# Moving the residual rows of the gathered tiles from GpSimd's DMA queue to SyncE's

## The chip, the cores and the metric

One NeuronCore of one Trainium2 chip runs the whole kernel in one launch. The metric is the device time in microseconds (us) of that core. The kernel before took 825.56 us, the median of 3 runs (822.13 to 827.24).

## The reference

The input x is 32 rows of 64 tokens by 512 features. Two residual blocks follow one another:

```python
x = x + attn(einsum('bct,bcd->bdt', x, cond_w[itok_B_0_7]), Wq, bq, Wk, bk, Wv, bv, Wo)   # linear attention, 16 heads
x = x + ffn (einsum('bct,bcd->bdt', x, cond2_w[itok_B_1_198]), Wr, br, W1, W2)

def ffn(x):                       # 2048 tokens, 16 blocks (experts) of 128 hidden units
    prob = softmax(xf @ Wr.T + br)
    _, idx = top_k(prob, 4)       # each token keeps 4 of its 16 blocks
    h = gelu(einsum('nf,ibf->nib', xf, W1b)) * mask[:, :, None]
    return einsum('nib,fib->nf', h, W2b)
```

What matters here is the end of the second block: the output row of a token is its row after attention plus the sum of the rows that its four chosen experts give.

## The kernel before, in words

The 32 batch rows are worked in 4 groups of 8 (512 tokens). The attention of group g runs beside the preparation of the second block for group g-1. Results of attention, with the residual added, go to the DRAM tensor x1.

The second block treats the first three groups (12 tiles of 128 tokens, `NT = 12`) by sorting. GpSimd scatters each token's row four times into pages of 128 rows in DRAM (`xg_d`), each page belonging to one expert. There are 64 pages (`NS = 64`). The last phase then runs 17 steps of a loop over q, 4 pages in each:

* SyncE loads the pages, each turned by the DMA (`load_slots`, L503, one DMA_TRANSPOSE at L513), 12 to 15 pages ahead, and after these it stores the finished pages of the step to `y_d` (`store_slots`, L515, the DMA at L520).
* TensorE multiplies a page by its expert's two matrices (into PSUM tiles M and F), ScalarE and VectorE apply the activation and move the result out (`y_evict`, ACT L952 and DVE L1356). There are four buffers `yb` for such results, so an eviction of page t waits until page t-4 has landed in DRAM. PSUM has three tiles for them, so TensorE can run three pages ahead of the evictions.
* The fourth group is computed densely, all 16 experts under a mask. From step 5 on its products (into Q) stand between those of the pages. `finish_dense` (L1373) makes its four output tiles and SyncE stores them (`store_dense`, L522, the DMA at L525).
* The 12 tiles that were sorted come back by `gather(m)` on GpSimd (L620): four indirect DMAs (L631) fetch, for the 128 tokens of tile m, the rows of the four experts from `y_d`. A fifth, direct DMA (L633) fetches the tile's rows of x1. `combine(m)` on VectorE (L1378) adds the five and `store_sum(m)` on GpSimd (L635, the DMA at L637) writes the sum to the output. Tiles 0 to 3 may be gathered when 32 pages are stored, tiles 4 to 7 after 48, tiles 8 to 11 after all 64.

`cb` holds three sets of five buffers, so three tiles can be under way. All are parts of tiles that attention no longer uses. All instructions stand in an order written out by hand. GpSimd's is

```python
            gather(0)
            for m in range(1, NT):
                gather(m)
                store_sum(m - 1)
            store_sum(NT - 1)
```

so that gather m+1 stands behind the store of tile m-1, which waits for `summed` of that tile. A gather of tile m >= 3 waits too until the store of tile m-3 has landed (`out_st`). VectorE has `combine(q - 9)` at the end of step q for q >= 9, and after the loop

```python
            finish_dense(1)
            for p in range(2, NP):
                combine(NT - 8 + 2 * p)
                combine(NT - 7 + 2 * p)
                finish_dense(p)
```

In SyncE's order, a step q has first its four page loads (up to q = 12), then the four stores of the pages before.

## Time and profile before

| | |
|---|---|
| runs | 822.13, 825.56, 827.24 us |
| profiled execution | 810.35 us, of which the span of the trace 808.6 us |
| mean granted TensorE clock | 0.964 of full speed |
| TensorE busy | 727.5 us (90%) |
| VectorE, ScalarE, GpSimd busy | 439.4 (54%), 345.6 (43%), 211.4 us (26%) |
| DMA | 155.67 MB, mean 193 GB/s |
| queue q1 (SyncE) | 185732 packets, 97.04 MB |
| queue q0 (GpSimd) | 9600 packets, 31.46 MB |

The span begins with the first instruction in the trace and ends with the last. Shares are of the span. A transfer's time to landing runs from the start of the instruction that issues it until its semaphore is complete. In every row that follows, times are us from the start of the span. One gathered tile moves four times 256 KB by its indirect DMAs, and 256 KB each by its load of x1 and its store.

### The profile page before, as it was taken

Reading aid. Unit: us, or ns where it says so; the run is one execution under the profiler, and the core shown is the slowest. Engines: PE = TensorE matmul, PEld = TensorE weight load, DVE = VectorE, ACT = ScalarE, POOL = GpSimd, SP = SyncE. Lnnn points to the kernel's source line nnn. Section 1 sums busy time; section 2 is a strip of 40 time slices with the busy share of each in tenths; the row PEclk is TensorE's granted clock in tenths of the full one; section 3 lists DMA queues with packets and bytes.
Section 4 is the critical chain, followed back from the end, with each engine's and each line's share of the span. In section 5 each row is a group of like instructions: output and inputs, shape, how many; then the busy total and the mean of one; then the engine's idle time right before and its main releaser. Section 6 shows DMA issues by size and latency. Waiting matters only on the chain.

```text
span 808.6 us, 14130 instructions
## 1 busy us (share of the span) xinstructions
PE 727.5 (90%) x5105; PEld 387.0 (48%) x5105; DVE 439.4 (54%) x903; ACT 345.6 (43%) x602; POOL 211.4 (26%) x228
## 2 busy tenths in 40 slices
PE   7999999999889999988999997897968999979991
PEld 3444554445455444545544454453546554535540
DVE  3689976345876534587663246953123334535532
ACT  4579753336554333754533165531232334423100
POOL 3330222112146211313621130350100004407372
PEclk9999999999999999988999999998999999989996
DMA  6658999845279942536994077799999979997864
GB/s 223 228 171 299 227 258 291 286 159 122 55 152 181 244 145 106 113 66 159 186 206 145 28 220 119 153 246 204 169 201 243 262 163 244 250 270 251 290 210 155
DMA packets 209208, 155.67 MB, mean 193 GB/s; under 512 B 159732, under 2 KB 163828, under 8 KB 209140
## 3 DMA queue, kind: packets, MB, share of 16 engines
q1 hardware_dynamic: 185732, 97.04, 52.4%
q0 software_dynamic: 9600, 31.46, 13.1%
q10 hardware_dynamic: 13808, 26.25, 10.6%
q8 instruction: 43, 0.70, 0.4%
q14 instruction: 25, 0.20, 0.1%
HBM read 56.15 MB, written 61.87 MB: 146 GB/s over the span
## 4 chain that ended last, share of the span: by engine, by line
PE 52%; DVE 16%; DMA 13%; SPq 6%; issue 5%; ACT 4%; POOL 2%; ACTq 0%; POOLq 0%
PE Q L1426 29%; PE F L1426 13%; PE M L1426 10%; DMA mids<-att 5%; SPq L513 4%; DMA mids<-xres 4%; DVE sq L1076 2%; DVE e L1071 2%; ACT u L740 1%; DVE att L1090 1%; DVE att L1099 1%; POOL mids L631 1%; DMA x_dram<-xres 1%; DMA kvf<-sk 1%; DMA mids<-in_wk_dram 1%
## 5 line engine op out<-in xcount | busy, mean ns | idle before, releaser
L1426 PE MATMUL Q<-hT,wa 128*128 128x512 f16 x960 | 228.4, 389 | 0.0
L1426 PE MATMUL Q<-wb,mids 128*128 128x512 f16 x768 | 177.6, 382 | 4.7 <-DMA mids<-xres 3.1
L1426 PEld LDWEIGHTS Q<-hT,wa 128*128 128x128 f16 x960 | 91.2, 100 | 104.7 <-issue 14.5
L1426 PEld LDWEIGHTS Q<-wb,mids 128*128 128x128 f16 x768 | 71.9, 99 | 87.7 <-DMA mids<-xres 3.7
L1426 PE MATMUL F<-wkv,hT 128*128 128x512 f16 x384 | 86.7, 379 | 1.8 <-DVE hT L1024 1.1
L569 POOL TENSOR_TENSOR xs<-xin,xs 128x512 f16<-128x512 f32 x28 | 33.1, 1182 | 174.9 <-ACT cws L676 174.9
L1426 PE MATMUL M<-kv,sq 128*128 128x129 f16 x768 | 56.3, 225 | 24.2 <-DVE sq L1076 19.2
L739 ACT ACTIVATE e<-Q,bq 128x512 f32<-128x512 f32 x64 | 43.9, 687 | 77.0 <-PE Q L1426 59.2
L1071 DVE SCALAR_TENSOR_TENSOR e<-e,u 128x512 f32<-128x512 f32 x64 | 45.6, 712 | 52.7 <-ACT u L740 52.5
L631 POOL DMA_INDIRECT mids<-y_dram,slot x40 | 39.7, 992 | 117.2 <-DMA y_dram<-vs 105.9
L1426 PEld LDWEIGHTS M<-kv,sq 128*128 128x128 f16 x768 | 49.7, 100 | 41.8 <-DVE sq L1076 23.2
L1426 PEld LDWEIGHTS F<-wkv,hT 128*128 128x128 f16 x384 | 36.7, 98 | 45.9 <-DVE hT L1024 1.4
L575 POOL TENSOR_TENSOR sk<-kvf,sk 128x512 f16<-128x512 f32 x16 | 19.2, 1199 | 144.7 <-ACT sk L719 144.7
L1064 DVE TENSOR_TENSOR kv<-F,kv 128x258 f16<-128x258 f32 x48 | 19.6, 425 | 63.5 <-ACT kv L732 63.5
L746 ACT ACTIVATE sq<-e 128x512 f16<-128x512 f32 x64 | 49.7, 777 | 2.1 <-PE M L1426 2.1
L1076 DVE TENSOR_TENSOR sq<-e,sq 128x512 f16<-128x512 f32 x64 | 47.9, 749 | 1.1 <-ACT sq L746 1.1
L756 ACT ACTIVATE att<-att 128x512 f16<-128x512 f32 x43 | 26.7, 621 | 44.7 <-DMA mids<-att 35.2
L1099 DVE TENSOR_TENSOR att<-att 128x512 f16<-128x512 f32 x43 | 32.0, 745 | 24.8 <-ACT att L756 24.7
L1090 DVE TENSOR_TENSOR att<-M,rden 128x512 f32<-128x512 f32 x64 | 44.2, 691 | 2.2
L732 ACT ACTIVATE kv<-F 128x258 f16<-128x258 f32 x48 | 17.4, 382 | 62.3 <-PE F L1426 61.3
L740 ACT ACTIVATE u<-Q,bq 128x512 f32<-128x512 f32 x64 | 43.5, 680 | 0.0
L587 POOL DMA_INDIRECT xg_dram<-kvf,slot x24 | 26.7, 1114 | 61.6 <-DVE slot L1203 45.5
(173 smaller groups left out, 999.3 us busy)
## 6 DMA issues: line engine op xcount, KB each, us to landing
xg_dram<-rows SPq DMA_DIRECT2D x64, 256.0 KB, 3.4
e<-in_w_dram ACTq DMA_DIRECT2D x16, 512.0 KB
ws_dram<-u ACTq DMA_DIRECT2D x16, 512.0 KB, 3.0
y_dram<-sk SPq DMA_DIRECT2D x32, 256.0 KB, 3.7
y_dram<-vs SPq DMA_DIRECT2D x32, 256.0 KB, 3.1
xin<-in_x_dram SPq DMA_DIRECT2D x16, 256.0 KB, 3.0
mids<-in_wq_dram SPq DMA_DIRECT2D x4, 1024.0 KB, 8.3
mids<-in_wo_dram SPq DMA_DIRECT2D x4, 1024.0 KB, 5.1
```

What stands on the lines that cost most here:

```text
L513: sp.dma_start_transpose(xT[t % NX], xg_d[128 * t:128 * t + 128, :]).then_inc(x_ld[t % NX], 16)
L569: pool.tensor_tensor(xs[:, s, 1, :], x1k[p] if (layer, g) == (1, GS) else xin[:, s, :], xs[:, s, 0, :], ALU.subtract)
L587: pool.indirect_dma_start(xg_d, bass.IndirectOffsetOnAxis(ap=slot[:, m, k:k + 1], axis=0), turned_rows[p], None).then_inc(scat[p], 16)
L631: pool.indirect_dma_start(cb[c][k], None, y_d[0:2048 * (m // NP + 2), :], bass.IndirectOffsetOnAxis(ap=slot[:, m, k:k + 1], axis=0)).then_ ...
L739: nc.scalar.activation(e[:, s, :], Q[s][:], ACT.Exp, bias=bq[:, h:h + 1], scale=1.0 / WS)
L740: nc.scalar.activation(u[:, s, :], Q[s][:], ACT.Identity, bias=bq1[:, h:h + 1], scale=1.0 / WS).then_inc(q_free[s], 1)
L746: nc.scalar.activation(sq[:, (h // GQ) % 2, 0, :, h % GQ // 2, :, h % 2], e[:, h % 2, :].rearrange("p (b s) -> p b s", b=GB), ACT.Copy).th ...
L1071: nc.vector.scalar_tensor_tensor(out=e[:, s, :], in0=e[:, s, :], scalar=1.0, in1=u[:, s, :], op0=ALU.min, op1=ALU.max).then_inc(e_ready, 1)
L1076: nc.vector.tensor_tensor(sq[:, (h // GQ) % 2, 1, :, h % GQ // 2, :, h % 2], e[:, h % 2, :].rearrange("p (b s) -> p b s", b=GB), sq[:, (h ...
L1090: nc.vector.tensor_tensor(att[:, n % 2, :, :].rearrange("p (b a) d -> p a b d", a=2), Mq[:, :, 0:2 * DV].rearrange("p a (b d) -> p a b d", ...
L1099: nc.vector.tensor_tensor(a16[:, 1, :, :], att[:, s, :, :], a16[:, 0, :, :], ALU.subtract).then_inc(att_lo, 1)
L1426: last = nc.tensor.matmul(out, lhs(a), rhs(b), start=(k == 0 and q == 0), stop=(k == n - 1 and q == len(PASSES) - 1))
```

## The change

The fifth buffer of each set in `cb` goes. Six buffers `rb` for the x1 rows take its place: three are the old fifth ones, three are new (the two bias tiles of attention and the second half of `xres`). Each has its own semaphores `r_in` (loaded) and `out_st` (stored). SyncE gets the loads of the x1 rows and the stores of the sums: loads 0 and 1 at the end of step 7, load q-6 at the end of every step q >= 8, and the store of tile q-10 in step q >= 10, behind that step's page loads and ahead of its page stores. The rest stands after the loop, between the stores of the dense tiles. GpSimd is left with the gathers. The gather of tile m >= 3 no longer waits for a store to have landed but for the sum of tile m-3.

```diff
-NX, NY, NC = 16, 3, 3
+NX, NY, NC, NR = 16, 3, 3, 6
...
+        rb = (midf[:, 6, :], midf[:, 13, :], xres[:, 0, :], bk1[:], bv[:], xres[:, 1, :])
...
+            def load_sum(m):
+
+                b = m % NR
+                if m >= NR:
+                    sp.wait_ge(out_st[b], 16 * (m // NR))
+                elif b == 2:
+                    sp.wait_ge(q_free[0], (SQ_ // 2) * NG + 1)
+                elif b == NR - 1:
+                    sp.wait_ge(q_free[1], (SQ_ // 2) * NG + 1)
+                sp.dma_start(rb[b], x1_d[2 * m:2 * m + 2, :, :].rearrange("b c t -> (b c) t")).then_inc(r_in[b], 16)
+
+            def store_sum(m):
+                sp.wait_ge(summed, m + 1)
+                sp.dma_start(out_d[2 * m:2 * m + 2, :, :].rearrange("b c t -> (b c) t"), rb[m % NR])\
+                    .then_inc(out_st[m % NR], 16)
...
                     for t in range(4 * q + NX - 4, 4 * q + NX):
                         load_slots(t)
+                if q >= 10:
+                    store_sum(q - 10)
                 if q:
                     for t in range(4 * q - 4, 4 * q):
                         store_slots(t)
-            for p in range(NP):
+                if q == 7:
+                    load_sum(0)
+                    load_sum(1)
+                if q >= 8:
+                    load_sum(q - 6)
+            load_sum(NT - 1)
+            store_dense(0)
+            store_sum(NT - 5)
+            store_dense(1)
+            for p in range(2, NP):
+                store_sum(NT - 8 + 2 * p)
+                store_sum(NT - 7 + 2 * p)
                 store_dense(p)
...
                 if m >= NC:
-                    pool.wait_ge(out_st[c], 16 * (m // NC))
+                    pool.wait_ge(summed, m - NC + 1)
                 for k in range(TOPK):
                     pool.indirect_dma_start(cb[c][k], None, y_d[0:2048 * (m // NP + 2), :],
                                             bass.IndirectOffsetOnAxis(ap=slot[:, m, k:k + 1], axis=0)).then_inc(got[c], 16)
-                pool.dma_start(cb[c][4], x1_d[2 * m:2 * m + 2, :, :].rearrange("b c t -> (b c) t")).then_inc(got[c], 16)
-
-            def store_sum(m):
-                pool.wait_ge(summed, m + 1)
-                pool.dma_start(out_d[2 * m:2 * m + 2, :, :].rearrange("b c t -> (b c) t"), cb[m % NC][4])\
-                    .then_inc(out_st[m % NC], 16)
-
-            gather(0)
-            for m in range(1, NT):
+
+            for m in range(NT):
                 gather(m)
-                store_sum(m - 1)
-            store_sum(NT - 1)
...
-                a, b, c, d, x = cb[m % NC]
-                dve.wait_ge(got[m % NC], 80 * (m // NC + 1))
+                a, b, c, d = cb[m % NC]
+                x = rb[m % NR]
+                dve.wait_ge(got[m % NC], 64 * (m // NC + 1))
...
                 dve.wait_ge(sum_own, 3 * m + 3)
+                dve.wait_ge(r_in[m % NR], 16 * (m // NR + 1))
                 nc.vector.tensor_tensor(x, x, a, ALU.add).then_inc(summed, 1)
```

## Rows read from the trace of the kernel before

**Rows 1.** Chain of waits, the end: start, us, and what the time went to.

```profile
765.65 2.81 DMA y_dram<-vs
...
787.56 5.46 DMA mids<-x_dram
```

**Rows 2.** Timeline of GpSimd, tiles 8 to 11: start, us, instruction, idle before and its end.

```profile
769.32 1.00 POOL L631 DMA_INDIRECT mids<-y_dram,slot  x1 [7.25 <-DMA y_dram<-vs]
...
774.11 0.59 POOL L633 DMA_DIRECT2D xres<-x_dram  x1
...
775.57 1.00 POOL L631 DMA_INDIRECT mids<-y_dram,slot  x1 [0.30 <-issue]
...
780.75 0.60 POOL L633 DMA_DIRECT2D mids<-x_dram  x1
...
782.56 0.99 POOL L631 DMA_INDIRECT mids<-y_dram,slot  x1 [0.30 <-issue]
...
789.04 1.01 POOL L631 DMA_INDIRECT mids<-y_dram,slot  x1 [0.30 <-issue]
...
792.88 0.95 POOL L631 DMA_INDIRECT xs<-y_dram,slot  x1 [0.30 <-issue]
```

**Rows 3.** Timeline of VectorE, the last tile and the last dense tile.

```profile
797.82 0.69 DVE L1382 TENSOR_TENSOR mids<-mids 128x512 f32<-128x512 f32 x1 [2.03 <-DMA xres<-x_dram]
...
800.49 0.68 DVE L1375 SCALAR_TENSOR_TENSOR att<-Q,att 128x512 f32<-128x512 f32 x1
```

**Rows 4.** Timeline of VectorE, steps 9 to 12: dense mask (L1365), last add of tile 0 (L1387).

```profile
684.32 0.69 DVE L1365 TENSOR_TENSOR xin<-xin,F 128x512 f32<-128x512 f32 x1 [1.75 <-ACT xin L964]
...
686.97 0.69 DVE L1387 TENSOR_TENSOR mids<-mids 128x512 f32<-128x512 f32 x1
...
708.71 0.69 DVE L1365 TENSOR_TENSOR xin<-xin,F 128x512 f32<-128x512 f32 x1 [1.11 <-ACT xin L964]
...
727.68 0.69 DVE L1365 TENSOR_TENSOR xin<-xin,F 128x512 f32<-128x512 f32 x1 [4.56 <-ACT xin L964]
```

**Rows 5.** Timeline of ScalarE: evictions of pages 40 and 44.

```profile
703.12 0.60 ACT L952 ACTIVATE sk<-M 128x512 f32<-128x512 f32 x1 [1.39 <-DMA y_dram<-sk]
...
719.36 0.60 ACT L952 ACTIVATE sk<-M 128x512 f32<-128x512 f32 x1 [5.43 <-DMA y_dram<-sk]
```

**Rows 6.** Busy time in one stretch: PE, PEld, DVE, ACT, POOL, granted clock, DMA share, GB/s.

```profile
718.00:726.00 8.00, 5.91 (x14) 1.93 (x15) 2.58 (x4) 2.81 (x5) 0.00 (x0) 0.60 1.03 236
```

**Rows 7.** Timeline of SyncE's queue: the page loads of steps 8, 10 and 11.

```profile
657.96 5.35 SPq L513 DMA_TRANSPOSE mids<-xg_dram  x4
...
682.35 12.70 SPq L513 DMA_TRANSPOSE sq<-xg_dram  x4
...
697.28 17.34 SPq L513 DMA_TRANSPOSE sq<-xg_dram  x4
```

**Rows 8.** L631 by itself, 769 to 794 us: the indirect DMAs of tiles 8 to 11.

```profile
DMA to landing us min/median/max: 3.5/3.7/4.5
```

**Rows 9.** L631 by itself, 673 to 683 us: the indirect DMAs of tiles 0 and 1.

```profile
DMA to landing us min/median/max: 6.1/6.5/6.9
```

**Rows 10.** L525 by itself, whole span: SyncE's stores of the dense tiles.

```profile
DMA to landing us min/median/max: 2.6/2.7/3.9
```

**Rows 11.** Timelines, step 16: last add of tile 6 (VectorE), first eviction after it (ScalarE).

```profile
760.50 0.69 DVE L1387 TENSOR_TENSOR mids<-mids 128x512 f32<-128x512 f32 x1
...
762.99 0.60 ACT L952 ACTIVATE sk<-F 128x512 f32<-128x512 f32 x1 [5.29 <-PE F L1426]
```

**Rows 12.** DMA queues, 682.35 to 714.6 us: packets, MB, share of 16 engines.

```profile
q1 hardware_dynamic: 7802, 3.75, 60.6%
q0 software_dynamic: 1516, 4.92, 50.6%
```

**Rows 13.** Timeline of GpSimd: first gathers of tiles 0 and 3.

```profile
673.05 1.00 POOL L631 DMA_INDIRECT mids<-y_dram,slot  x1 [82.18 <-DMA y_dram<-vs]
...
701.03 0.99 POOL L631 DMA_INDIRECT mids<-y_dram,slot  x1 [0.30 <-DMA y_dram<-sk]
```

More of the change, by code:

```diff
@@ L183, in adaln_attn_ffn @@
         hd = wb
-        cb = ((midf[:, 1, :], midf[:, 2, :], midf[:, 3, :], midf[:, 5, :], midf[:, 6, :]),
-              (midf[:, 7, :], midf[:, 9, :], midf[:, 10, :], midf[:, 11, :], midf[:, 13, :]),
-              (midf[:, 14, :], midf[:, 15, :], xsf[:, 0, :], xsf[:, 1, :], xres[:, 0, :]))
+        cb = ((midf[:, 1, :], midf[:, 2, :], midf[:, 3, :], midf[:, 5, :]),
+              (midf[:, 7, :], midf[:, 9, :], midf[:, 10, :], midf[:, 11, :]),
+              (midf[:, 14, :], midf[:, 15, :], xsf[:, 0, :], xsf[:, 1, :]))
+        rb = (midf[:, 6, :], midf[:, 13, :], xres[:, 0, :], bk1[:], bv[:], xres[:, 1, :])
         xg_d = nc.dram_tensor("xg_dram", [ROWS, 2 * T], F16, kind="Internal").ap()
@@ L271, in adaln_attn_ffn @@
         summed = sem("summed")
-        out_st = [sem(f"out_st{i}") for i in range(NC)]
+        r_in = [sem(f"r_in{i}") for i in range(NR)]
+        out_st = [sem(f"out_st{i}") for i in range(NR)]
         maskT_ps = sem("maskT_ps")
@@ L537, in _ @@
                         store_slots(t)
-            for p in range(NP):
+                if q == 7:
[10 more added lines that the diff above has]
+                store_sum(NT - 7 + 2 * p)
                 store_dense(p)
             sp.wait_ge(fin_st, 16 * NP)
-            for c in range(NC):
-                sp.wait_ge(out_st[c], 16 * (NT // NC))
+            for q in out_st:
+                sp.wait_ge(q, 16 * (NT // NR))
         @block.gpsimd
@@ L626, in gather @@
                     pool.wait_ge(o_free, NP * NG + 1)
-                    pool.wait_ge(q_free[0], (SQ_ // 2) * NG + 1)
                 if m >= NC:
-                    pool.wait_ge(out_st[c], 16 * (m // NC))
+                    pool.wait_ge(summed, m - NC + 1)
                 for k in range(TOPK):
```

## The prediction

> **What bounds the kernel now.** I read the chain of waits first, from its end backwards, then GpSimd's timeline beside VectorE's there, then the steps of the last phase, looking for the one that is longer than its neighbours. Two stretches can be touched by the change.
>
> The first is the tail. The last page of the experts is stored at 765.65 and takes 2.81 us to land [rows 1]; from then on the chain is GpSimd's: gathers of tiles 8 to 11 in a row [rows 2], the x1 load of tile 10, which takes 5.46 us and ends a wait of VectorE [rows 1], the sum of tile 11, which starts at 797.82 when its x1 rows have come, and the last dense tile at 800.49 behind it [rows 3]. TensorE is no part of it. So the tail, from 768.5 to 808.6, is 40.1 us of one serial queue on GpSimd.
>
> The second is steps 9 to 12. The dense mask operation comes at 684.32 and again two steps later at 708.71, so a step takes 12.2 us; the next one takes 18.97, to 727.68 [rows 4]. Against 12.2 that is a loss of 6.8 us. It is made by the queue of SyncE: the eviction of page 40 waited 1.39 us for the store of an earlier page, and that of page 44 waited 5.43 [rows 5]. The wait is followed by a stretch at a mean granted clock of 0.60, part of it at the lower level of 1.2 GHz, after TensorE had idled [rows 6], which with the wait makes up the 6.8. The stores were late because they stand behind the page loads: four of these take 5.35 us to issue when GpSimd moves nothing, but 12.70 and 17.34 us beside its gathers [rows 7].
>
> **The tail, part by part.** On GpSimd the change takes away, between one gather and the next, one x1 load, one wait for a sum and one output store. A tile's gather proper ends 0.30 us after its x1 load starts (that is the gap before any next issue, [rows 2]). The next gather could then start at 774.41, 781.05 and 787.86 and starts at 775.57, 782.56 and 789.04: 1.16 + 1.51 + 1.18 = 3.85 us saved over tiles 8 to 10, loads, stores and waits together. The start of the gathers at 769.32 hangs on the landing of page 63 and is not moved by this. The last indirect DMA so starts at 792.88 - 3.85 = 789.03. It lands 3.7 us later at the median of its neighbours, 4.5 at most [rows 8]: 792.7 to 793.5. The x1 rows of tile 11 were issued by SyncE long before (its queue is empty after the last page store), so the sum starts at 792.7 and not at 797.82: **5.1 us** earlier. The longer landing makes it 4.3. If three gathers in flight landed as slowly as those of tiles 0 and 1, 6.5 us [rows 9], it would be 2.3. The high end is 5.4, with the shortest landing of 3.5. I take 5.1, since the landing row is of this very stretch.
>
> The new wait is for the sum of tile m-3. For tile 11 that is tile 8, whose four rows have landed by 777 or so, while the gather of 11 is due at 785: nothing. Behind the last sum, SyncE now issues two stores where it issued one and GpSimd the other. Both land in about 2.7 us [rows 10], and the second one still waits for the dense tile, which comes 0.6 us after the sum: nothing, at most 0.3 for the first issue. VectorE does the same adds.
>
> **SyncE's queue, part by part.** It gets 12 loads and 12 stores. None of the waits should hold what is queued behind: the store of tile q-10 waits for a sum that VectorE made in the step before. The margin is smallest in step 16, where the sum of tile 6 is ready at 761.2 and the first page is evicted at 762.99 [rows 11]; 1.8 us of cover. If it went, all four page stores of the step, and with them the tail, would be late by the excess. The x1 loads are six steps ahead of their use, and loads from tile 6 on wait for a store of two steps earlier: nothing. The issue time itself lies in SyncE's idle time, except in steps 10 and 11.
>
> **Steps 9 to 12.** What is moved lessens the traffic there. Between 682.35 and 714.6 GpSimd's queue carried 4.92 MB [rows 12], which is 19 of its transfers of 0.26 MB: the gathers of tiles 2 and 3, three x1 loads, three stores and what was in flight of tile 1's gather. The two groups of page loads took 12.70 + 17.34 - 2 x 5.35 = 19.3 us more than undisturbed [rows 7]: 3.9 us per MB, as if the page loads stood still while the other queue moved. After the change two loads and two stores are left in that stretch, on SyncE's own queue, of the six: 0.5 MB less, or 2.0 us. That is the least that bytes alone give. But the gathers also come earlier. The gather of tile 3 started at 701.03 [rows 13], held by the stores before it; now it needs only the sum of tile 0, ready at 687.7 [rows 4], and it follows the gather of tile 2 directly, at about 688. So the page loads of step 10 stand beside two gathers and those of step 11 beside none. The wait of 5.43 for the latter, and the low clock after it, go: 6.8 us. In their place the eviction of page 40 is later by the gather of tile 3, 1.05 MB x 3.9 = 4.1 us, less one 0.26 MB transfer that has left this step, 1.0: 3.1 us. Net **3.7 us** saved. The ends are 2.0 (bytes alone) and 6.8 (the slack of four buffers swallows the rest); I take 3.7 because it is built on the order of issue, near the lower end because every gather still passes beside page loads.
>
> The rows show why the queues disturb each other so: in this stretch SyncE's queue moved 7802 packets of 480 bytes in the mean and GpSimd's 1516 of 3.2 KB [rows 12]. The Trainium skill ("DMA: Bandwidth & Descriptors", section "Queues, rings and completion order") says that each DMA engine serves its queues in turn, a packet at a time; the slow page loads agree with it.
>
> **Sum.** 5.1 + 3.7 = 8.8 us. The profiled execution took 808.6 us of span, 1.75 more in all; it lies 15.2 us under the median of the runs shown, which I take as an offset that both kernels have. The span after would be 799.8, and the time 825.56 - 8.8 = **816.8 us**.
>
> **The rivals.** *Tail alone.* The same bytes pass through the same engines beside the same page loads, so the stall of steps 11 and 12 only moves; 5.1 is left, span 803.5, time 820.5. For it: of 4.9 MB 4.4 remain. Against it: the gaps between gathers close and the load of step 11 is alone. The Trainium skill (same page, "Issuing engines are not separate DMA queues") says just this, that issuing from another engine saves only the sequencer's issue time; in the tail the trace agrees, since what is counted there is issue time and waits. Chance 0.22.
>
> *Slow landing.* The change does not do what it says, because three gathers in flight land at 6.5 us each [rows 9]; the depth is then worth only 2.3 us and the stall stays: span 806.3, time 823.3. Against it, the tail has no page loads. Chance 0.06.
>
> *The stall grows* (the other side). Gathers 0 to 3 run from 673 to 693 without a pause. The page stores of step 9 sit in SyncE's queue behind page loads, and if they land only when the fourth gather has landed, at 693.1 + 6.5 = 699.6, the eviction of page 36, due at about 690, is 9.5 us late; with a spell at low clock (the 1.4 that 6.8 has over 5.43) 10.9. If the old stall of 6.8 comes all the same, the tail's 5.1 is outweighed: +5.8, span 814.4, time 831.4. It decides from the point at which more than 5.1 us of new wait stand ahead of evictions in steps 10 to 12. For it: a gather every 5.1 us is 205 GB/s. Against it: the queues take turns and the first two gathers ran back to back already, without a wait before step 11. Chance 0.14, half of it under 1%.
>
> **The numbers.** My forecast has 0.58, with times from 812 to 819. No-change measurements differ by about 1%, 8.3 us here. Of the 0.58, 0.40 lies beyond that and 0.18 within, the forecast being skewed to the larger gain of 11.9 (5.1 + 6.8, time 813.7). The tail alone and slow landing are within, as is half of the growing stall. So faster 0.40, within 1% 0.53, slower 0.07. The range goes from 811 (813.7 less the 3 us by which runs of before differ) to 825, which takes in tail alone and slow landing and leaves out the growing stall.
>
> **What would show it.** The tail: gathers of tiles 8 to 11 start 5.1 to 5.5 us apart and the last sum begins 24 us after the first of them instead of 28.5. Steps 9 to 12: the gather of tile 3 at 688, page loads of step 11 in under 8 us, the wait of page 44 gone and that of page 40 at 3 to 4 us; the steps from 684 to 728 together about 40 us instead of 43.4. It would be wrong if a wait for a page store appears in step 10, if SyncE waits for a sum ahead of page stores, or if the landing of the last gathers goes above 4.5 us.

## The result and the profile after

The changed kernel takes 805.5 us, the median of 10 runs (788.73 to 816.0), beside 821.15 us (808.19 to 827.24, 10 runs) of the kernel before on the same chip; the ratio is 0.975, with a 95% interval from 0.965 to 0.985. It is faster, and by more than forecast: 15.7 us between the medians where 8.8 was predicted, and 805.5 lies outside the range from 811 to 825. Executions of one kernel spread over 20 to 35 us, so the ratio, which compares only those within 1.5% of the fastest of each kernel, moves between sets of runs (0.975, 0.979 and 0.992 in three sets). Where a few us matter I use the mean of all runs: 817.7 before (102 runs in six sets, standard error 0.7), 804.2 after (29 runs in four, 1.1). The difference is 13.5 us with a standard error of 1.3, and 11.9 between the medians of the same runs; "give or take" means one standard error from here on. Where the ratio and the mean of a variant disagree, both are given, and what only one of them shows is not called shown.

The profiled execution took 797.16 us, its span 795.4, against 810.35 and 808.6. The timeline of GpSimd in the tail answers to [rows 2]. There are only gathers now, and the issue of each indirect DMA follows the last one by 1.25 us or a little more:

```profile
764.62 1.06 POOL L661 DMA_INDIRECT mids<-y_dram,slot  x1 [17.76 <-DMA y_dram<-vs]
...
769.72 0.94 POOL L661 DMA_INDIRECT mids<-y_dram,slot  x1 [0.30 <-issue]
...
775.23 1.15 POOL L661 DMA_INDIRECT mids<-y_dram,slot  x1 [0.30 <-issue]
...
780.42 1.10 POOL L661 DMA_INDIRECT mids<-y_dram,slot  x1 [0.31 <-issue]
...
784.78 1.02 POOL L661 DMA_INDIRECT xs<-y_dram,slot  x1 [0.30 <-issue]
```

VectorE's last sum, which answers to [rows 3], is now ended by the gather itself and not by an x1 load:

```profile
789.52 0.69 DVE L1404 TENSOR_TENSOR mids<-mids 128x512 f32<-128x512 f32 x1 [3.81 <-DMA xs<-y_dram,slot]
```

It starts 24.9 us after the first gather of tile 8, before 797.82 - 769.32 = 28.5. From its start to the end of the span there are 5.9 us, where there were 10.8. In the page loop SyncE's queue shows the stretch of [rows 7], with the loads of x1 (L538) and the output stores (L542) between page loads and page stores:

```profile
679.91 13.86 SPq L515 DMA_TRANSPOSE sq<-xg_dram  x4
693.82 0.58 SPq L542 DMA_DIRECT2D out_dram<-mids  x1
...
696.92 1.30 SPq L538 DMA_DIRECT2D bv<-x_dram  x1
698.26 10.98 SPq L515 DMA_TRANSPOSE sq<-xg_dram  x4
```

The page loads of step 10 are slower than before (13.86 against 12.70), those of step 11 faster (10.98 against 17.34). The waits of ScalarE, as in [rows 5], have become one, a step earlier, and it is no shorter:

```profile
704.23 0.60 ACT L973 ACTIVATE sk<-M 128x512 f32<-128x512 f32 x1 [5.81 <-DMA y_dram<-sk]
```

The mask operations, as in [rows 4], stand at 681.00 and 723.78. That is 42.8 us for what took 43.4. So of the 13.2 us between the two spans, 3.6 + 4.9 lie in the tail, 0.7 in the time from the last page store to the gather of tile 8, and 0.6 in steps 9 to 12. Nearly all of the remaining 3.4 was there before step 9, most of it in code that the change does not touch: the first page store (L520, L522) stood at 601.1 and now at 597.6.

### The profile page after: what moved, and what is told of

Same layout as the page of the kernel before. It is cut to its first block, busy times and chain, and to the rows that moved or that the text cites. A ratio compares the mean times of both kernels' runs of the same rounds, so it can differ in the third digit from the quotient of the medians.

```text
span 795.4 us, 14142 instructions
## 1 busy us (share of the span) xinstructions
PE 723.4 (91%) x5105; PEld 386.2 (49%) x5105; DVE 439.7 (55%) x903; ACT 345.3 (43%) x602; POOL 198.6 (25%) x204
## 3 DMA queue, kind: packets, MB, share of 16 engines
q10 hardware_dynamic: 13808, 26.25, 10.8%
## 4 chain that ended last, share of the span: by engine, by line
PE 54%; DVE 15%; DMA 12%; SPq 7%; issue 5%; ACT 4%; POOL 2%; ACTq 1%; POOLq 0%; DVEq 0%
PE Q L1449 30%; PE F L1449 14%; PE M L1449 10%; DMA mids<-xres 4%; SPq L515 4%; DMA y_dram<-sk 2%; DVE sq L1097 2%; DMA mids<-att 2%; DVE e L1092 2%; ACT u L761 1%; POOL mids L661 1%; DVE att L1111 1%; DMA kvf<-sk 1%; DVE att L1120 1%; DMA x_dram<-xres 1%
## 5 line engine op out<-in xcount | busy, mean ns | idle before, releaser
L1449 PE MATMUL Q<-hT,wa 128*128 128x512 f16 x960 | 226.1, 386 | 0.0
L1449 PE MATMUL M<-kv,sq 128*128 128x129 f16 x768 | 57.3, 228 | 26.2 <-DVE sq L1097 19.5
L600 POOL TENSOR_TENSOR xs<-xin,xs 128x512 f16<-128x512 f32 x28 | 33.3, 1188 | 174.0 <-ACT cws L697 174.0
L1449 PEld LDWEIGHTS M<-kv,sq 128*128 128x128 f16 x768 | 50.7, 101 | 44.0 <-DVE sq L1097 23.7
L753 ACT ACTIVATE kv<-F 128x258 f16<-128x258 f32 x48 | 17.4, 382 | 61.9 <-PE F L1449 60.9
```

The source lines that it names most:

```text
L600: pool.tensor_tensor(xs[:, s, 1, :], x1k[p] if (layer, g) == (1, GS) else xin[:, s, :], xs[:, s, 0, :], ALU.subtract)
L1449: last = nc.tensor.matmul(out, lhs(a), rhs(b), start=(k == 0 and q == 0), stop=(k == n - 1 and q == len(PASSES) - 1))
```

## The experiments

For each trace I read three stretches. **A** is the start of the first page store. **B** runs from the first mask operation of step 9 to that of step 12 (684.32 to 727.68 in the first trace of before). **C** runs from the end of the last page store's issue to the end of the span. The recorded expectations call B "mask 8 to mask 14". Undisturbed, B is three steps of 12.2 us, 36.6. "Mean" is that of the runs, beside the mean of the kernel before in the same set. The ratio, with its 95% interval, is the one explained above.

| kernel | mean (runs) | before, beside it | ratio | A | B | C |
|---|---|---|---|---|---|---|
| before, first trace | 819.4 (10) | | | 601.1 | 43.4 | 42.6 |
| before, three more traces | 818.3 (6), 816.3 (1), 802.6 (1) | 817.7, 816.7, 816.7 | 1.012 (0.996 to 1.027) for the six | 593.7, 596.0, 597.9 | 42.9, 53.8, 37.0 | 43.3, 43.2, 43.3 |
| changed, first trace | 803.8 (10) | 819.4 | 0.975 (0.965 to 0.985) | 597.6 | 42.8 | 33.5 |
| changed, again | 801.6 (6) | 817.9 | 0.979 (0.974 to 0.984) | 597.6 | 45.7 | 32.2 |
| changed, third | 805.0 (12) | 818.3 | 0.992 (0.987 to 0.997) | 601.7 | 46.0 | 33.8 |
| changed, fourth trace | 813.2 (1) | 816.7 | | 612.7 | 45.4 | 32.4 |
| before, last store on SyncE | 813.5 (12) | 817.9 | none | 594.8 | 37.4 | 38.0 |
| changed, last store on GpSimd | 811.3 (6) | 817.9 | 0.989 (0.984 to 0.993) | 607.9 | 47.8 | 39.6 |
| changed, six page buffers | 804.8 (6) | 817.9 | 0.974 (0.967 to 0.981) | 613.0 | 36.6 | 33.3 |
| before, no early gathers | 808.6 (12) | 817.7 | 0.998 (0.994 to 1.003) | 601.7 | 37.3 | 44.1 |
| changed, no early gathers | 794.7 (6) | 817.7 | 0.981 (0.970 to 0.992) | 595.9 | 36.6 | 33.4 |
| changed, gathers two deep | 797.3 (6) | 816.4 | 0.976 (0.969 to 0.982) | 599.0 | 37.8 | 33.9 |
| changed, page stores on ScalarE | 808.5 (12) | 816.4 | 0.993 (0.989 to 0.997) | 604.0 | 52.4 | 32.6 |
| before, page stores on ScalarE | 825.3 (6) | 816.4 | 1.015 (1.008 to 1.023) | 591.6 | 60.9 | 42.5 |
| x1 loads alone on SyncE | 809.4 (12) | 817.7 | 0.996 (0.990 to 1.003) | 602.6 | 36.9 | 42.6 |
| output stores alone on SyncE | 809.5 (12) | 818.3 | 0.999 (0.993 to 1.005) | 600.2 | 54.9 | 34.6 |
| changed, two early gathers | 797.5 (6) and 798.9 (6) | 818.3, 816.7 | 0.988 (0.980 to 0.995), 0.983 (0.973 to 0.992) | 598.6, 601.8 | 36.6, 36.8 | 33.6, 34.6 |

### The same kernels again

The changed kernel, unedited, beside the kernel before:

> The changed kernel once more, beside the kernel before on the same chip, to tell what belongs to the change from what differs between executions. Step 1 of the page loop stood at 597.6 us in its first trace and at 601.1 in the one of before, though no instruction ahead of it was changed. Theory 'execution' : these 3.6 us are chance; the time from the first page store to the end of the span (197.8 us after, 207.5 before) comes out again within 2 us, while the time up to it varies by several us, and the ratio of the fast runs is 0.980 to 0.992. Theory 'change': the part ahead of step 1 is again about 3.6 us shorter than before, and the ratio stays at 0.975 or lower.

Ratio 0.979 (0.974 to 0.984). A is 597.6 again, but the kernel before gave 593.7 in its second trace, so the 3.4 us of the first pair do not belong to the change: A varies by 19 us over the traces in which SyncE issues the page stores (593.7 to 613.0), in code that these kernels share. From the first page store on, the changed kernel took 199.8 us. The theory "execution" holds; its ratio was a little too high.

> The kernel before once more, against itself: what two sets of runs of one kernel differ by, and a second trace of it. Expected: a ratio of 0.995 to 1.005. The page store wait in steps 10 to 12 is the part that is open: in its first trace it cost 6.8 us, but the experiment that only moved the last store, the same up to there, had no such wait at all (37.4 us from the step 9 to the step 12 mask, where 36.6 is undisturbed). Theory 'chance': the stall differs between executions of one kernel and comes out anywhere from 0 to 11 us here. Rival 'fixed': 42.5 to 44.5 us again, and the 37.4 has another cause.

Ratio to itself 1.012 (0.996 to 1.027), which shows how wide a set of six runs is. B came out at 42.9, from other waits than in the first trace (2.77 us for a store in step 11, 1.74 for the next); "chance" was expected to spread wider, and the further traces below show that it does.

> The changed kernel a third time, to compare the two other runs of this call with it on the same chip. Expected: 0.978 to 0.984 of the kernel before; a wait of 5 to 8 us for a page store in step 11, 42 to 46 us from mask 8 to mask 14, last sum 23.5 to 25 us after the gather of tile 8 and 5.9 us before the end.

Ratio 0.992 (0.987 to 0.997), the weakest of the three sets. B 46.0 with a wait of 8.72 us, last sum 25.2 us after the gather of tile 8 and 5.9 before the end, as expected.

### Where the end comes from: the last store's queue

The output store of tile 11 alone, moved in the kernel before:

```diff
-            store_sum(NT - 1)                   # GpSimd
...
+            sp.wait_ge(summed, NT)              # SyncE, ahead of store_dense(NP - 1)
+            sp.dma_start(out_d[2 * NT - 2:2 * NT, :, :].rearrange("b c t -> (b c) t"), cb[(NT - 1) % NC][4])\
+                .then_inc(last_st, 16)
```

> The kernel before, with one edit: the output store of tile 11 is issued by SyncE, ahead of the last dense store. Theory 'drain': GpSimd's closing drain of 7.5 us, which starts when its last DMA has been issued, is what ended the kernel before, 4.6 us after the last data had landed. Its last DMA is then the store of tile 10, about 4.8 us earlier, so the span ends at about 804.2 to 804.5 instead of 808.6, that is 4 us less from the start of the last sum to the end (6.5 instead of 10.8). Rival 'landing': the end is set by the landing of the last stores and a fixed closing time, the same for any queue: 10.5 to 10.8 us from the start of the last sum to the end, no gain.

And moved back in the changed kernel, where GpSimd issues it after all gathers:

```diff
-                store_sum(NT - 7 + 2 * p)       # SyncE, for p = NP - 1
...
+            pool.wait_ge(summed, NT)            # GpSimd, behind the gathers
+            pool.dma_start(out_d[2 * NT - 2:2 * NT, :, :].rearrange("b c t -> (b c) t"), rb[(NT - 1) % NR])\
+                .then_inc(last_st, 16)
```

> The changed kernel, with one edit: the output store of tile 11 is issued by GpSimd again. Theory 'drain': GpSimd's drain starts after that store, 3.6 us after the start of the last sum, and takes 7.5 us, so that the end comes 10.8 to 11.2 us after the start of the last sum instead of 5.9: 5 us slower than the changed kernel. Rival 'landing': 5.9 to 6.2 us, no difference.

From the start of the last sum to the end: 5.9 us in the first (before 10.8) and 11.9 in the second (changed 5.9). The closing instructions of GpSimd and SyncE, all recorded at the line of the block that holds the whole program (L70), show why. Columns: queue, instruction, shortest/median/longest in ns, first and last start in us. In the kernel before:

```profile
L70 POOLq DRAIN  x1: 7508/7508/7508, 800.8 to 800.8; - x1
L70 SPq DRAIN  x1: 7/7/7, 804.0 to 804.0; - x1
L70 SPq EVENT_SEMAPHORE  x1: 17/17/17, 808.5 to 808.5; - x1
```

In the changed kernel:

```profile
L70 POOLq DRAIN  x1: 16238/16238/16238, 777.5 to 777.5; - x1
L70 SPq DRAIN  x1: 7/7/7, 795.2 to 795.2; - x1
```

With the last store on GpSimd again:

```profile
L70 POOLq DRAIN  x1: 8628/8628/8628, 807.7 to 807.7; - x1
L70 SPq DRAIN  x1: 7/7/7, 811.0 to 811.0; - x1
```

SyncE, which waits for all output to have landed, was done at 804.0 in the kernel before. GpSimd's drain went on to 808.3, 6.9 us past the end of its last DMA's issue at 801.4, and the program ended with it. In the changed kernel GpSimd's last DMA is a gather issued by 785.8; its drain is over at 793.7, 7.9 us later, under the last sum and store. The theory "drain" is shown by both edits, one each way, in their traces. In the runs the first gained 4.4 us (give or take 3.3, which alone would show nothing) and the second lost 7 to 10 against the changed kernel.

### The wait in steps 9 to 12

Six buffers for page results, four for x1 rows:

```diff
-NX, NY, NC, NR = 16, 3, 3, 6
+NX, NY, NC, NR = 16, 3, 3, 4
-        yb = (skf[:, 0, :], skf[:, 1, :], vsf[:, 0, :], vsf[:, 1, :])
+        yb = (skf[:, 0, :], skf[:, 1, :], vsf[:, 0, :], vsf[:, 1, :], bv[:], xres[:, 1, :])
-        rb = (midf[:, 6, :], midf[:, 13, :], xres[:, 0, :], bk1[:], bv[:], xres[:, 1, :])
+        rb = (midf[:, 6, :], midf[:, 13, :], xres[:, 0, :], bk1[:])
```

> The changed kernel with six buffers for page results instead of four; the x1 rows get four buffers instead of six for it, and are loaded a step later. Page loads, gathers and stores are the same. Theory 'buffers': the stall of 5.8 us in step 11 is an eviction that waits for the store of the page four before it; with six buffers it waits for the page six before, stored half a step (about 6 us) or more earlier. The wait for a page store in steps 10 to 12 falls below 1 us, the four steps from 681 to 724 us take 37 to 38 us instead of 42.8, and the kernel is 5 to 6 us faster than the changed one. Rival 'bandwidth': in steps 9 to 12 the DMA engines are the bound and a further buffer only moves the wait by a step: 41 to 43 us, no gain.

B is 36.6: the steps are undisturbed, with one wait of 0.88 us. The page loads of step 10 took 16.63 us here, so the page stores were late and yet no eviction had to wait for long: it seems to be the reuse of the four buffers that turns late page stores into a stall. It is one trace, and the kernel before once had 37.0 without the edit, so this is not shown. The runs do not show the gain: 804.8 in the mean of six (standard error 3.7), ratio 0.974 (0.967 to 0.981). They can't exclude it either. The trace has 51.9 us from the first mask operation of the loop to B where others have 48.8 to 50.1; I did not follow that up.

The gathers of tiles 0 to 3 left out, in both kernels (their tiles get x1 alone; x1 loads and stores stay, VectorE has one operation for each of these tiles instead of four). In the kernel before, beside the waits that follow from it:

```diff
-                for k in range(TOPK):
+                for k in range(TOPK if m >= NP else 0):
```

> The kernel before without the indirect gathers of tiles 0 to 3 (their expert rows are left out of the output; x1 loads, stores and all else stay). It takes the gathers away from beside the page loads. Theory: no wait for a page store in steps 9 to 12 (36.6 us for the four masks from 684 to 728 instead of 43.4), and the time falls by the mean stall of the kernel before. Together with the next run it splits the 16 us between the kernels: if the stall's part is real in the mean, before gains more from this edit than the changed kernel (9 to 12 us against 6); if both gain the same within 2 us, the stall has no part in the difference and all of it is the tail.

808.6 us in the mean of 12 runs (standard error 1.2), 9.1 less than before (give or take 2.0). The ratio shows no gain, 0.998 (0.994 to 1.003). So the early gathers cost 9 us in the mean, while the fastest executions of the kernel before (802.66 in this set) are no slower than those without the gathers (805.47).

> The changed kernel without the indirect gathers of tiles 0 to 3 (their expert rows are left out of the output; x1 loads, stores and all else stay). No wait for a page store in steps 9 to 12, 36.6 us there instead of 42.8. The tail is untouched, so against the kernel before without the same gathers it should be faster by tail and drain alone: 3.6 to 4.8 us up to the last sum and 4.9 us behind it, 9 to 10 us. If the difference is 15 or more, something ahead of step 9 differs between the kernels that no step of the prediction has.

794.7 us in the mean of 6 (2.6), 9.5 less than the mean of the changed kernel (give or take 2.8): about the same cost. Neither trace has a wait for a page store after step 4; B is 37.3 and 36.6. As far as these runs tell, the change took nothing off the mean stall. With the stall out of both, 13.9 us (give or take 2.9; ratios to the kernel before 0.998 and 0.981) are left between them, where the tail in their traces gives 10.7 (44.1 and 33.4 us for C).

One wait put back, so that two tiles and not three are gathered at a time:

```diff
-                if m >= NC:
-                    pool.wait_ge(summed, m - NC + 1)
+                if m >= 2:
+                    pool.wait_ge(summed, m - 1)
```

> The changed kernel with one wait put back: the gather of tile m >= 2 waits for the sum of tile m-2, so that only two tiles are gathered at a time, as the stores in GpSimd's order made it before. Theory: in the tail the depth is worth little, because a gather (5 us) and a sum of the tile two before it are about equally long: the gather of tile 10 waits for the sum of tile 8 (its rows land 4 us after the gather's last issue, sum 2.8 us: 7 us against 5), so 2 us per tile for two tiles, 3 to 5 us slower than the changed kernel; last sum 27.5 to 29 us after the gather of tile 8 instead of 24.9. Rival: depth is nothing and the removed loads and stores are all: 24.5 to 25.5 us. In steps 9 to 12 the gather of tile 3 comes at about 695 instead of 685; if early gathers make the stall worse, the wait of 5.8 to 8.2 us in step 11 shrinks; if traffic alone counts, it moves to step 12.

In the tail I was wrong: the last sum came 25.4 us after the gather of tile 8, against 23.7 to 25.2 with three deep. The gather of tile 10 waited 2.0 us and that was all. The third tile in flight is worth 1 us there, going by the means. In steps 9 to 12 B fell to 37.8, the longest wait there to 1.2 us, and the runs came out at 797.3 (standard error 3.4), ratio 0.976 (0.969 to 0.982): 6.9 us less than the changed kernel, give or take 3.6. That fits the case in which early gathers close together make the stall worse; one trace does not show it.

All page stores moved to ScalarE, in the changed kernel and in the kernel before:

```diff
-                if q:                            # SyncE
-                    for t in range(4 * q - 4, 4 * q):
-                        store_slots(t)
...
+                    store_slots(4 * q - 4)       # ScalarE, behind gelu(q)
+                    store_slots(4 * q - 3)
                     y_evict(4 * q - 2)
+                    store_slots(4 * q - 2)
+                    store_slots(4 * q - 1)
```

> The changed kernel with all page stores issued by ScalarE instead of SyncE: in each step two behind the page's activation, two behind its second eviction. SyncE keeps the page loads, x1 loads and output stores. Theory 'queue': evictions wait because the page stores stand behind page loads in SyncE's queue, in issue and in its rings; it holds for steps 10 to 12 (5.8 to 10.7 us of wait in the traces) and for steps 1 to 4 too, where four evictions wait 5 to 9 us each. Steps 10 to 12 then run undisturbed (36.6 us from mask 8 to mask 14), steps 1 to 5 at the pace of the page loads, 5.6 us instead of 8.3, so that the time from the first page store to mask 8 falls from 83.5 us by 8 to 12, and the kernel is 14 to 20 us faster than the changed one (ratio to the kernel before 0.955 to 0.965). Rival 'bandwidth': the DMA engines are the bound in both places and stores land as late from another queue; 0 to 4 us gained.

808.5 us in the mean of 12 runs (1.4), ratio 0.993 (0.989 to 0.997): no gain but 4 us lost against the changed kernel. Theory "queue" fell. The page stores no longer stood behind page loads, but the page loads got slower (24.41 us for four in step 10 and 21.68 in step 11, where the changed kernel has 13.86 to 23.30 and 5.66 to 10.98), and the page stores of steps 9 to 12 took 12 to 16 us from issue to landing in the median, where the changed kernel has 3 to 5. "Bandwidth" is nearer, though it had no loss in it.

> The kernel before with the same edit, all page stores issued by ScalarE. With the stall out of both kernels, the difference between this and the run before it is a second measure of the tail, free of steps 10 to 12: 10 us if tail and drain are all (as the traces say: 33 against 43 us from the last page store to the end), 15 or more if something else belongs to the change.

825.3 us in the mean of 6 (2.4), ratio 1.015 (1.008 to 1.023). The premise did not hold: the stall was out of neither kernel, B is 52.4 and 60.9. Three queues are busy at once in steps 9 to 12, and eight page loads took as long as four steps should. SyncE's queue shows them as one entry:

```profile
672.83 51.60 SPq L513 DMA_TRANSPOSE sq<-xg_dram  x8
```

The queues in that stretch (672 to 725 us), with packets, MB and share of 16 engines, are

```profile
q1 hardware_dynamic: 7090, 1.77, 43.8%
q0 software_dynamic: 1646, 5.38, 42.7%
q10 hardware_dynamic: 1570, 2.86, 23.5%
```

SyncE's queue (q1) moved 250 bytes a packet, GpSimd's (q0) 3.3 KB and ScalarE's (q10) 1.8 KB. With 6.45 us per page load, where one takes 1.3 to 1.4 alone, this is the strongest sign in the study that page loads lose beside other busy queues. But the longest waits of VectorE in B are not for page loads or page stores. VectorE's order has the sum of tile 0 ahead of the next mask and page evictions, and that sum waited for its rows, in the changed kernel (first line) and in the kernel before (second):

```profile
704.52 0.69 DVE L1405 TENSOR_TENSOR mids<-mids 128x512 f32<-128x512 f32 x1 [12.04 <-DMA mids<-y_dram,slot]
693.11 0.69 DVE L1383 TENSOR_TENSOR mids<-mids 128x512 f32<-128x512 f32 x1 [14.32 <-DMA mids<-x_dram]
```

ScalarE, which now also waits for VectorE's evictions before it stores them, stood still behind these for 7.6 and 11.5 us. So the edit tests more than the queue of the stores: it also puts waits into ScalarE's order, and what each costs was not separated. The difference between the two kernels is 16.8 us (give or take 2.8), more than the tail (9.9 by C), but with 8.5 us between their B in these traces it is no measure of the tail free of steps 10 to 12.

### The halves of the change

x1 loads on SyncE, output stores on GpSimd in the old order:

> One half of the change: the x1 loads come from SyncE into the six buffers, the sums are stored by GpSimd as before, in its old order. Theory: the drain of GpSimd still ends the kernel, 10.8 to 11.9 us behind the start of the last sum; of the tail the loads' share is saved, the last sum starts 26 to 27 us after the gather of tile 8 (before 28.5, changed 24.9), since the landing of the last gather and not that of a load behind it starts the sum and each gather follows 0.6 us sooner, while waits for the sums stay. In all 2 us less than before, and 12 to 14 more than the changed kernel. Rival: the loads are the whole of the tail's gain, 24.5 to 25 us.

809.4 us in the mean of 12 runs (2.0), 8.3 less than before. The ratio, 0.996 (0.990 to 1.003), shows no gain. The trace has the tail almost unchanged: the last sum 27.1 us after the gather of tile 8, 12.8 to the end, since GpSimd's drain took 9.5 us here; C 42.6. B was 36.9.

Output stores on SyncE, each gather ending with its x1 load as before:

> The other half of the change: the sums are stored by SyncE and GpSimd's order has gathers alone, but each gather still ends with its x1 load on GpSimd's queue, into the six buffers. Theory 'parts add': the two halves give the whole. The drain is gone from the end (the last DMA of GpSimd is the x1 load of tile 11, 4 us ahead of the last sum, so 5.9 to 7 us behind the start of the last sum instead of 10.8), the waits between gathers too; each gather is 0.6 us longer by its load and a sum starts about 1 us later, when the load has landed: last sum 26 to 27.5 us after the gather of tile 8. Then 7 to 8 us less than before, 810. Rival 'loads carry the rest': what is open comes with the x1 loads that GpSimd's queue no longer moves beside page loads; then this kernel gains only its 6 to 7 us of tail, and loads alone 8, which adds up to the 15. Rival 'stores carry all': 803, as the changed kernel, and the 8 us of the loads alone were chance.

809.5 us in the mean of 12 (1.3), 8.8 less than before. Last sum 26.1 us after the gather of tile 8, 5.9 to the end, C 34.6: 8.5 us less than before, as the theory says for its tail. The ratio, 0.999 (0.993 to 1.005), shows no gain. B was 54.9, the worst with page stores on SyncE: the four page loads of step 10 took 24.88 us and an eviction waited 17.48.

```profile
681.96 24.88 SPq L515 DMA_TRANSPOSE sq<-xg_dram  x4
```

In the means the two halves gain 8.3 and 8.8 (give or take 2.6 and 2.2), the whole 13.5: "parts add" is not excluded, and no half is shown to carry the rest.

### More traces of B, and a version that beats both

> The kernel before, a look only. If its stall is larger in the mean than the traces so far say, mask 8 to mask 14 takes 45 us or more here; if those were typical, 37 to 43.5 us. From the last page store to the end 42.5 to 44 us. The first page store anywhere from 593 to 608 us.

> The same again: mask 8 to mask 14 45 us or more if the stall of the kernel before is larger than its first traces say, 37 to 43.5 us if they were typical; 42.5 to 44 us from the last page store to the end.

B was 53.8 in the first and 37.0 in the second: one and the same kernel, with a stall of 17.2 us and of 0.4. In the first, SyncE's page loads of steps 10 and 11 took

```profile
677.52 17.74 SPq L513 DMA_TRANSPOSE sq<-xg_dram  x4
...
702.62 16.64 SPq L513 DMA_TRANSPOSE sq<-xg_dram  x4
```

> The changed kernel, a look only: 42.5 to 48 us from mask 8 to mask 14, 32 to 34 us from the last page store to the end, the first page store anywhere from 593 to 608 us.

B 45.4, C 32.4, and A at 612.7, later than the expected 608.

Half of the early gathers put off until the page loads are over:

```diff
-                    pool.wait_ge(q, 64 * (m // NP + 2))
+                    pool.wait_ge(q, 64 * (max(m // NP, 1 if m >= 2 else 0) + 2))
...
-                if q >= 9:
-                    combine(q - 9)
+                for m in {9: (0,), 10: (1,), 13: (2,), 14: (3, 4), 15: (5, 6), 16: (7,)}.get(q, ()):
+                    combine(m)
```

(SyncE's output stores follow: tile 2 in step 14, 3 and 4 in step 15, 5 and 6 in step 16.)

> The changed kernel with the gathers of tiles 2 and 3 put off until 48 pages are stored, when there are no page loads left, and VectorE's sums and SyncE's stores moved with them (sum of tile 2 in step 13, 3 and 4 in step 14, 5 and 6 in step 15, 7 in step 16). Only the gathers of tiles 0 and 1 stand beside page loads. Theory: half of the stall of steps 9 to 12 goes, or all if two gathers fit into the slack: 36.6 to 39 us from mask 8 to mask 14 instead of 42.8 and 45.7, and the gather of tile 8 still starts when page 63 has landed, 2.5 to 3.5 us behind the last page store. 3 to 7 us faster than the changed kernel, 0.970 to 0.975 of the kernel before. Rival: GpSimd or VectorE, which now have six gathers and six sums in steps 13 to 16, are late, the gather of tile 8 starts 2 to 5 us after page 63 has landed, and nothing is gained.

> The version with two early gathers again: 36.6 to 38 us from mask 8 to mask 14 and no wait for a page store, 33 to 34 us from the last page store to the end, 797 to 800 us in the mean of its runs, which is 0.970 to 0.980 of the kernel before. If the first result was chance, 802 to 805.

797.5 and 798.9 us, together 798.2 (12 runs, standard error 1.5), 6.0 us less than the changed kernel (give or take 1.9) and 19.5 less than before; ratios to before 0.988 (0.980 to 0.995), beside 0.992 of the changed kernel on the same chip, and 0.983 (0.973 to 0.992). B is 36.6 and 36.8, with no wait. SyncE's page loads of steps 10 and 11 are

```profile
680.58 9.40 SPq L515 DMA_TRANSPOSE sq<-xg_dram  x4
...
693.81 7.09 SPq L515 DMA_TRANSPOSE sq<-xg_dram  x4
```

The last page stores took 3.6 to 4.7 us to land instead of 2.0 to 2.2, and the gather of tile 8 starts 4.2 and 4.7 us behind the last page store instead of 2.7: part of the gain is given back there. It beats both kernels, though the intervals of the ratios alone would not say so against the changed one.

## Why the prediction was wrong

The prediction said 816.8 us and the median was 805.5, 11.3 less. Of these, 7.9 lie in the starting value and 4.7 in the gain, 13.5 instead of 8.8 by the means; 1.3 go the other way, between median and mean of the changed kernel. In the mechanism the step that failed is the "nothing" behind the last sum.

**The sum up to the last sum: right, a little high.** Forecast 5.1 us between the gather of tile 8 and the last sum. In the four traces of the changed kernel it is 24.9, 23.7, 25.2 and 23.8 us, before 28.5, 28.8, 28.9 and 28.8: 4.35 us saved, with the forecast's ends at 2.3 and 5.4. The last gather landed 4.7 us after its issue in the first trace and not 3.7, and single indirect DMAs took up to 1.46 us. That the three pauses in GpSimd's order vanish, was right. The third tile in flight has little part in it, since two deep does nearly as well. The start of the gather of tile 8 was said not to move; against the last page store it came 0.9 us earlier in the mean (2.65 instead of 3.54 us behind the end of its issue).

**"Nothing" behind the last sum: the step that failed.** I wrote that SyncE issues two stores where it issued one and GpSimd the other, that both land in about 2.7 us, and priced it at nothing. The stores did behave so, and landed in 2.0 and 2.1 us. But the last data landed at 803.8 in the trace of before and the span ended at 808.6, and I took these 4.8 us for a closing time that both kernels have. They were GpSimd's drain. It goes on for 7 to 9 us past its last DMA, and the change moves that DMA from behind the last sum to ahead of it: 4.9 us, seen in all four traces of each kernel and shown by the two edits of one store.

**Steps 9 to 12: 3.7 us forecast, nothing found.** B was 42.8, 45.7, 46.0 and 45.4 in the changed kernel, and 43.4, 42.9, 53.8 and 37.0 in the kernel before, means of 45.0 and 44.3 (the variants with only the last store moved had 47.8 and 37.4). The price per MB held in the mean. The page loads of steps 10 and 11 together took 30.0, 32.5, 34.4 and 22.7 us before, 19.2 more than undisturbed in the mean, and 24.8, 29.0, 27.5 and 27.8 after, 16.6 more: 2.6 us less, where the forecast by bytes was 2.0. The step that failed is what followed from the order. The gather of tile 3 did move ahead, to 685 us (forecast: 688), and the page loads of step 11 fell from 15.9 us in the mean to 7.3. But those of step 10 rose from 14.1 to 20.0 (13.9, 23.3, 20.6 and 22.1), by 5.9 us where 3.1 was forecast, and the wait of page 40 came out at 5.8, 8.2, 8.7 and 8.3 us, not 3 to 4. The wait of page 44, which was to be saved, was in the first trace of before alone; in its second and third the stall was at page 40 and after, as in the changed kernel. So the waits were read from one trace of a stretch that differs by 17 us between executions. The rows don't show why four page loads take 13.9 us once and 23.3 another time beside the same gathers.

**The rivals.** "Tail alone" was nearest, at a price of 10.1 us instead of 5.1: C is 43.1 before and 33.0 after, in the mean of four traces each. "Slow landing" was not seen. "The stall grows" is not excluded: where the early gathers follow each other directly (the changed kernel, its last store on GpSimd, output stores alone) B was 42.8 to 54.9 in six traces, 47.1 in the mean; where they stand apart (the kernel before, its last store on SyncE, x1 loads alone, two deep) 36.9 to 53.8 in seven, 41.3 in the mean. That is 5.8 us, give or take about 3. SyncE did wait for sums, up to 5.5 us in step 14, where the cover was least (the prediction had step 16); but in steps 13 to 16, where these waits stand, the page stores followed their eviction by the usual 0.6 us in all four traces of the changed kernel.

**Luck.** In the traces C and B together give 9.4 us, 10.1 less 0.7, close to the 8.8 forecast. That is luck: 5.8 us were missing (4.9 of drain, 0.9 ahead of the gather of tile 8) and 4.5 too many (3.7 of stall, 0.75 in the tail), beside the 0.7 of B.

**The offset.** I took 15.2 us from trace to median as common to both. Against the first traces the means of the runs lie 7.4 us higher before and 7.0 after, but that is chance: over all four traced executions the distance is 9.4 us before (808.3 in their mean) and 0.6 after (803.6), give or take more than 3 each. And the median of three runs from which I started was 7.9 us above the mean of the 102 that came. That alone moves the predicted time: 817.7 - 8.8 would have been 808.9.

**What stays open.** Of 13.5 us (give or take 1.3; 11.9 by medians) in the runs, the traces account for 10.1 in C. The pair without the early gathers says 13.9 and the one with page stores on ScalarE 16.8 (give or take 2.9 each), the latter with 8.5 us in B. Some 2 to 3 us seem to be there beyond the tail. The four traces of before were of faster executions than its runs in the mean, by 9.4 us, so what its slower executions lose they need not show: with B at 37.0 to 53.8 in four traces, its mean is fixed to 3.5 us at best, and A differs by up to 19 us without any change. Profiled executions are too few to tell, and I can't name the cause.

## What to carry to other kernels

Look at what each engine does after its last instruction: in this kernel the closing drain, which goes on for 7 to 9 us past GpSimd's last DMA, ended the program, and issuing the last store from another engine took 5 us off in the trace. Before a stall is priced, take a second and third trace of the unchanged kernel, since one that hangs on two queues in competition was 0.4 us in one execution here and 17.2 in another. And where transposing loads feed a loop, try to keep other queues quiet beside them: putting half of the gathers off by some 39 us gained 6, while giving the stores a queue of their own, and their waits to ScalarE, lost 4.

## What the runs showed of the hardware

* GpSimd's drain lasted to 6.9, 7.9, 6.8 and 8.0 us past the end of its last DMA's issue, in the kernel before, the changed one, and the two with the last store moved, and to 8.9 in both halves of the change; SyncE's took 7 ns once its waits were over.
* Four DMA transposes of 128 rows took 5.4 us to issue alone, 5.3 to 7.0 in steps 10 to 12 of the two versions without early gathers, and 8.0 to 24.9 beside gathers (six traces of the changed kernel and its variants have over 20 in step 10); eight took 51.6 us beside two other busy queues. The Trainium skill ("DMA: Bandwidth & Descriptors", section "Queues, rings and completion order") has each DMA engine take a packet from each busy queue in turn, by which small packets would get one turn for each large one of every other queue. The slow page loads, with packets of 250 to 480 bytes beside others of over 3 KB, agree; no run here varied the size of packets alone.
* The same page (section "Issuing engines are not separate DMA queues") says that issuing DMAs from several engines at once saves only the sequencer's issue time. In these runs nothing was saved: page stores from ScalarE instead of SyncE cost the kernel before 9 us (825.3 against 816.4) and the changed one 4. How much of that is the queue and how much the waits in ScalarE's order, no run here separates.
